# A macaron block on one core: the first feed-forward stage and the attention in one block, the first pair's fills beside the last feed-forward batch, the first pair written out

## The chip, the cores and the metric

The kernel runs on one core of a Trainium2 chip. The core has five engines with a queue of instructions each: TensorE (PE: matrix products and transposes), VectorE (DVE), ScalarE (ACT), GpSimd (POOL) and SyncE (SP, which only issues transfers here). They run beside each other and wait for each other on semaphores; each takes its own instructions strictly in order. Sixteen DMA engines move data between the chip's memory and the core's SBUF. The metric is the device time of one execution in microseconds (us); smaller is better.

## What is computed

Cut to what matters, for an input x of 4 batches x 1024 tokens x 256 features (float32):

```python
x = x + 0.5 * ffn(layernorm(x), gate_up, down)        # 4 experts, token t goes to expert t % 4
x = x + attention(layernorm(x), Wq, Wk, Wv, Wo)       # 16 heads of 128, rotary, causal softmax
x = x + 0.5 * ffn(layernorm(x), gate_up, down)        # the same weights again
```

`ffn` is silu(x @ gate) * (x @ up) @ down with 256 inner features per expert.

## The kernel before

Every product is done in three passes: each operand is split into a rounded high part and the rest as a low part (names `_hi`, `_lo`), and `passes` (L51) gives hi*hi, hi*lo, lo*hi. ACT makes most high parts, DVE or POOL the low ones.

`macaron` calls three stages one after the other, `ffn_stage` (tag `ffn1_`), `attention_stage` and `ffn_stage` (tag `ffn2_`). Each opens its own `nc.Block()`, in which each engine has one program; a block ends for all engines before the next begins. The stages talk through the chip's memory: the first writes x1 and its normalised, transposed, split form `xnt`, the attention writes x2, the last writes the output. SBUF, PSUM and the semaphores are given out per stage.

The feed-forward stage works on 4 batches k of 4 steps e (one expert's 256 tokens each; n = 4k + e). Batch 0 and batch 3 are written out, batches 1 and 2 are a hardware loop (`batches`). At step n PE does `gate_up_of(n + 2)` (24 matmuls of 256 columns) and `down_of(n)` (12); at e = 0 and 2 also `turn_in`, the transposes of the next batch's input. ACT and DVE make sigmoid, silu, `make_inner`, `inner_high`; POOL `inner_low`; DVE `add_y` adds the result to `x_out`; SP stores it, waits for the store and loads the next batch's residual into the same place (`load_residual`). In the first stage (`post` true) each result is normalised again (`result_stats`, `root_out`, `normalise_out`) and transposed a batch later by `turn_out`/`turn_out_hi`/`turn_out_lo` at step `out_step`; SP stores the batch's 2 MB of `xnt`, and ACT waits for that store before it overwrites `xo_hi`. The loop's body handles the input of batch k + 2 (`input_stats`, `normalise`, `root`) and fetches that of batch k + 3 (`fetch_input`, modulo 4), so that in batch 2 the input of a batch that doesn't exist is handled, and in batches 1 and 2 four fetches of 512 KB are not needed. The last batch's transposes run after the loop.

The attention works on 32 pairs of heads (4 batches x 8). `batches` (attention's own) is a hardware loop over pairs 0 to 30 and a written-out pair 31. The loop's body has 16 steps s; what each engine does at which step is an order written out by hand (`QKV_FILLS`, `OUT_FILLS`, `WEIGHTS`, `QK_SPLITS`). At step s of pair n PE issues the scores of step s + 1 (`scores`), turns the probabilities of step s (`turn`), adds a part of the context (`add_context`), and beside it makes queries, keys and values of pair n + 1 (`fill`, 12 fills of 12 matmuls of 256 columns, into two banks `ps_f`) and the output products (`fill_out`, 8 of 6 matmuls). DVE makes the rotary products of a fill (`products`), POOL their sum (`rotate`), SP moves halves across partitions (`shift`: two transfers, a wait for the first, a third), ACT makes `qk_high`, POOL `qk_low`. At steps 0 to 3 the body finishes the context of the pair before, and its first four output products (w < 4, at steps 0, 2, 5, 6) also belong to the pair before. For pair 0 these work on zeroed tiles (DVE's memsets, L1214 to L1225).

Ahead of the loop stands a prologue: SP loads weights, `xt`, rotary tables, mask; DVE scales the query weights (`scale_q`), ACT and POOL split the weights (`w_hi`, `w_lo`), PE does the 12 fills of pair 0 in two banks, and the engines above follow. ps_t, ps_g, ps_u, ps_y are the feed-forward stage's four pairs of PSUM banks; ps_s (5), ps_f (2) and ps_c (1) are the attention's.

Of the kernel before, what the change touches and what calls it, by code (L numbers as in the profile page):

```python
# [11 lines left out]

# [12 lines left out]
P = 128  # L25
# [37 lines left out]
def ffn_stage(nc, tag, src, dst, gate_up, down, ident, xnt):  # L63

    post = xnt is not None
    with ExitStack() as ctx:
        def sb(name, shape, dt=F32):
            return ctx.enter_context(nc.sbuf_tensor(tag + name, shape, dt))

        def ps(name, shape):
            return ctx.enter_context(nc.psum_tensor(tag + name, shape, F32))

        def signal(name):  # L80
            return ctx.enter_context(nc.semaphore(tag + name))

        gu_raw = sb("gu_raw", [P, E, KT, 2 * I])
        gu_hi = sb("gu_hi", [P, E, KT, 2 * I], F32R)
        gu_lo = sb("gu_lo", [P, E, KT, 2 * I], F32R)
        dn_raw = sb("dn_raw", [P, E, KT, D])
        dn_hi = sb("dn_hi", [P, E, KT, D], F32R)
        dn_lo = sb("dn_lo", [P, E, KT, D], F32R)
        idn = sb("idn", [P, P])
        x_in = sb("x_in", [P, NCH, E, D])  # L90
        xn = sb("xn", [P, NCH, E, D])
        xt_hi = sb("xt_hi", [P, KT, E, NCH, P], F32R)
        xt_lo = sb("xt_lo", [P, KT, E, NCH, P], F32R)
        x_out = sb("x_out", [P, NCH, E, D])
        xn_out = sb("xn_out", [P, NCH, E, D])
        xo_hi = sb("xo_hi", [P, KT, S], F32R)
        xo_lo = sb("xo_lo", [P, KT, S], F32R)
        mhalf = sb("mhalf", [P, E])

        stats = sb("stats", [P, NCH, E, 6])  # L100
        mv = sb("mv", [P, NCH, E, 2])
        var = sb("var", [P, NCH, E])
        minus_mean = sb("minus_mean", [P, NCH, E])
        rstd = sb("rstd", [P, NCH, E])
        shift_in = sb("shift_in", [P, NCH, E])
        o_stats = sb("o_stats", [P, 2, NCH, 6])
        o_mv = sb("o_mv", [P, 2, NCH, 2])
        o_var = sb("o_var", [P, 2, NCH])
        o_minus_mean = sb("o_minus_mean", [P, 2, NCH])
        o_rstd = sb("o_rstd", [P, 2, NCH])  # L110
        o_shift = sb("o_shift", [P, 2, NCH])
        sig = sb("sig", [P, 2, CH])
        silu_g = sb("silu_g", [P, 2, CH])
# [596 lines left out]
def bank(kind, idx, m, final=False):  # L710


    if final:
        return idx % 2
# [744 lines left out]
```

## Time and profile before

| | us |
|---|---|
| median of 3 runs | 2140.13 |
| lowest and highest | 2138.3, 2140.7 |
| profiled execution, its own time | 2139.55 |
| span of its trace | 2137.8 |

| engine | busy, share of the span |
|---|---|
| PE | 95% |
| DVE | 78% |
| ACT | 62% |
| POOL | 51% |

Shares of the span say little here, since 90% of it is the loop over pairs. What is asked of the profile is where the stages meet: a table of busy times by 20 us stretches, the list of who waited for whom in the stretch between the stages, and each engine's instructions in order of time. In a line of the timeline the first number is the start, the second the time it took (of several merged instructions, all of them), then engine, line, operation, what is written and read, and in brackets the idle time before it and what ended that.

### The profile page before, as it was taken

To read this page: it belongs to the slowest core of one execution; us is meant where nothing else is said; L and a number is where in the kernel's file an instruction comes from. 1 tells how busy PE (TensorE), PEld (TensorE's weight loads), DVE (VectorE), ACT (ScalarE), POOL (GpSimd) and SP (SyncE) were. 2 spreads that over 40 slices of the span, in tenths; PEclk is the share of its full clock that TensorE was granted. 3 is DMA by queue.
4 is the path that set the end of the run, shared out by engine and by line. 5 is a ranking of instruction groups with operands and counts; after the bars stand their busy time and mean duration, and the time that the engine had idled before them with its cause. 6 is when DMAs were issued, how large, how long until landed. Compare 5 with 4: busy or idle time off the path is not lost. (4 is left out here: it accounts for less than half of the span.)

```text
span 2137.8 us, 48080 instructions
## 1 busy us (share of the span) xinstructions
PE 2040.3 (95%) x14448; PEld 1903.0 (89%) x14448; DVE 1663.1 (78%) x3908; ACT 1325.3 (62%) x3239; POOL 1099.6 (51%) x1080
## 2 busy tenths in 40 slices
PE   6849999999999999999999999999999999999868
PEld 6848999999999999999999999999999999998768
DVE  7856887777777887888777777788788877777676
ACT  6725666666666666666666666666666666666554
POOL 4436555555555555555555555555555555554143
PEclk9979999999999999999999999999999999999979
DMA  5562111111313111111312111111221111111064
GB/s 188 199 228 76 45 38 48 49 37 42 88 49 88 49 44 47 44 43 38 88 52 71 44 49 49 49 49 44 85 81 44 41 49 47 37 44 49 11 200 146
DMA packets 107682, 147.97 MB, mean 69 GB/s; under 512 B 10752, under 2 KB 71808, under 8 KB 106752
## 3 DMA queue, kind: packets, MB, share of 16 engines
q1 hardware_dynamic: 104768, 137.08, 22.7%
q10 hardware_dynamic: 2880, 10.49, 1.4%
q8 instruction: 15, 0.25, 0.1%
q14 instruction: 19, 0.16, 0.0%
HBM read 76.22 MB, written 20.97 MB: 45 GB/s over the span
## 5 line engine op out<-in xcount | busy, mean ns | idle before, releaser
L1031 ACT ACTIVATE probs<-ps_s,neg_max 128x512 f32<-128x512 f32 (+3 forms) x768 | 442.8, 585 | 243.7 <-DVE neg_max L1141 243.7
L1038 ACT ACTIVATE pt_hi<-ps_s 128x512 fp32r<-128x512 f32 (+3 forms) x768 | 349.2, 493 | 361.2 <-PE ps_s L1303 360.9
L1148 DVE TENSOR_TENSOR pt_lo<-ps_s,pt_hi 128x512 fp32r<-128x512 f32 (+3 forms) x768 | 403.2, 553 | 206.6 <-ACT pt_hi L1038 200.9
L963 POOL TENSOR_TENSOR qk_lo<-qk_raw,qk_hi 128x512 fp32r<-128x512 f32 x256 | 327.4, 1290 | 457.5 <-ACT qk_hi L1015 457.5
L1303 PE MATMUL ps_s<-idn,probs 128*128 128x128 f32 x2304 | 338.7, 274 | 2.5 <-ACT probs L1031 2.4
L1295 PE MATMUL ps_s<-qk_hi 128*128 128x512 f32 (+3 forms) x768 | 283.0, 368 | 1.9 <-DVE pt_lo L1148 1.0
L1314 PE MATMUL ps_c<-pt_hi,v_hi 128*128 128x512 f32 (+3 forms) x776 | 272.3, 351 | 11.5 <-DVE pt_lo L1148 11.5
L1303 PEld LDWEIGHTS ps_s<-idn,probs 128*128 128x128 f32 x2304 | 266.3, 140 | 16.9 <-ACT probs L1031 3.8
L1314 PE MATMUL ps_c<-pt_lo,v_hi 128*128 128x512 f32 (+3 forms) x776 | 268.8, 346 | 0.0
L1314 PE MATMUL ps_c<-pt_hi,v_lo 128*128 128x512 f32 (+3 forms) x776 | 268.6, 346 | 0.0
L1295 PE MATMUL ps_s<-qk_lo,qk_hi 128*128 128x512 f32 (+3 forms) x768 | 267.3, 348 | 0.0
L1295 PE MATMUL ps_s<-qk_hi,qk_lo 128*128 128x512 f32 (+3 forms) x768 | 265.1, 345 | 0.0
L969 POOL TENSOR_TENSOR v_lo<-v_raw,v_hi 128x1024 fp32r<-128x1024 f32 x64 | 153.9, 2405 | 156.0 <-ACT v_hi L1021 156.0
L1174 DVE SCALAR_TENSOR_TENSOR x<-ps_f,rden,x 128x256 f32<-128x256 f32 x520 | 225.9, 476 | 8.0 <-PE ps_f L1283 7.8
L1122 DVE TENSOR_TENSOR prod_a<-ps_f,cs 128x512 f32<-128x512 f32 x256 | 176.0, 688 | 40.5 <-PE ps_f L1267 34.1
L956 POOL TENSOR_TENSOR qk_raw<-prod_a 128x256 f32<-128x256 f32 x256 | 189.2, 739 | 10.4 <-POOL qk_lo L963 6.9
L1141 DVE CUSTOM_DVE_ANT_0 ps_s<-ps_s,msk,neg_part 128x128 f32<-128x128 f32 (+3 forms) x256 | 141.8, 554 | 65.7 <-PE ps_s L1295 59.6
L957 POOL TENSOR_TENSOR rot<-prod_b 128x256 f32<-128x256 f32 x256 | 189.4, 740 | 0.0
L1314 PEld LDWEIGHTS ps_c<-pt_hi,v_hi 128*128 128x128 f32 x776 | 147.2, 190 | 31.4 <-DVE pt_lo L1148 16.3
L1123 DVE TENSOR_TENSOR prod_b<-ps_f,cs 128x512 f32<-128x512 f32 x256 | 174.3, 681 | 0.0
L1133 DVE TENSOR_REDUCE neg_part<-ps_s 128x1 f32<-128x512 f32 x256 | 173.0, 676 | 0.0
L1283 PE MATMUL ps_f<-w_hi_o,ctx_hi 128*128 128x256 f32 x520 | 163.5, 314 | 3.2 <-DVE ctx_lo L1153 2.7
(120 smaller groups left out, 5739.7 us busy)
## 6 DMA issues: line engine op xcount, KB each, us to landing
qk_raw<-rot SPq DMA_DIRECT2D x256, 128.0 KB, 2.3
qk_raw<-qk_raw SPq DMA_DIRECT2D x128, 128.0 KB, 2.2
raw_q<-in_L_attn_Wq_dram SPq DMA_DIRECT2D x34, 256.0 KB, 2.5
raw_k<-in_L_attn_Wk_dram SPq DMA_DIRECT2D x34, 256.0 KB, 2.5
raw_v<-in_L_attn_Wv_dram SPq DMA_DIRECT2D x33, 256.0 KB, 2.6
raw_o<-in_L_attn_Wo_dram SPq DMA_DIRECT2D x32, 256.0 KB, 2.7
x<-x SPq DMA_DIRECT2D x16, 512.0 KB, 3.8
ffn_x_in<-in_L_attn_x_dram ACTq DMA_DIRECT2D x10, 512.0 KB, 4.8
```

The lines of the kernel that those rows point to most:

```text
L956: pool.tensor_tensor(qk_raw[:, kind, 0, cols], prod_a[:, idx % 2, 0], prod_a[:, idx % 2, 1], ALU.subtract)
L957: pool.tensor_tensor(rot2[:, g % 2, 256 * (t % 2):256 * (t % 2) + 256], prod_b[:, idx % 2, 0], prod_b[:, idx % 2, 1], ALU.add).then_inc(ro ...
L963: pool.tensor_tensor(qk_lo[:, kind, h, toks], qk_raw[:, kind, h, toks], f(qk_hi[:, kind, h, toks]), ALU.subtract).then_inc(qk_lo_done, 1)
L1031: act.activation(probs[:, s % 2, CH * c:CH * c + k], ps_s[:, score_bank(ci), 0:k], ACT.Exp, bias=neg_max[:, s % 4:s % 4 + 1], scale=-1.0 i ...
L1038: act.activation(pt_hi[i // 4][:, 4 * c:4 * c + k // P, P * (i % 4):P * (i % 4) + P], ps_s[:, score_bank(ci), 0:k].rearrange("p (j q) -> p ...
L1122: dve.tensor_tensor(prod_a[:, idx % 2], pair, cs[:, t], ALU.mult)
L1123: dve.tensor_tensor(prod_b[:, idx % 2], pair, cs[:, t, ::-1], ALU.mult).then_inc(prod_done, 1)
L1148: dve.tensor_tensor(pt_lo[i // 4][:, at[0], at[1]], ps_s[:, score_bank(ci), 0:k].rearrange("p (j q) -> p j q", q=P), f(pt_hi[i // 4][:, at ...
L1174: last = dve.scalar_tensor_tensor(out=x[:, t], in0=ps_f[:, bank("o", w, n, final), D * u:D * u + D], scalar=rden[:, h, t:t + 1], in1=x[:, ...
L1295: last = pe.matmul(ps_s[:, score_bank(ci), 0:k], q, kk, start=j == 0, stop=j == 2)
L1303: last = pe.transpose(ps_s[:, score_bank(ci), P * j:P * j + P], probs[:, s % 2, CH * c + P * j:CH * c + P * j + P], idn[:, :])
L1314: last = pe.matmul(ps_c[:, first:], a, b, start=j == 0 and m == 0, stop=j == final and m == 2)
```

## The change

It builds the first feed-forward stage and the attention as one block, with one program for each engine: the feed-forward program, with calls into the attention's prologue, and then the attention's. Five things come with it:

1. Every tile has a fixed place (`PLACES`, `place`). The attention's tiles lie over those of the feed-forward stage, except `w_hi`, `w_lo`, `axt_*`, `ax`, `rot2`, `msk`, which are its own. The eight PSUM banks are shared: the first four fills of pair 0 go to the banks of `ps_t`, the next to `ps_f` (which are ps_g[0] and ps_u[0]). Nothing is zeroed.
2. The feed-forward loop over batches is written out in both feed-forward stages, without the input work of batches that don't exist (`k + 2 < B`, `k + 3 < B`).
3. SP issues the attention's loads (`loads`) at the start of batch 2, the second weights at step 1 of batch 3, and `shift(0, e)` at each step e of batch 3. DVE scales the first query weights at step 1 of batch 2. The weights' splits are at (2,1), (2,2), (2,3) on ACT and (2,2), (2,3), (3,0) on POOL.
4. In batch 3 each step has two of the eight query and key fills on PE, two `products` on DVE, two `rotate` on POOL. The four value fills follow the last `down_of`. `qk_high` of the first half is on ACT at step 3. The last `turn_out` is split: banks 0 and 1 after the value fills, banks 2 and 3 in step 0 of pair 0.
5. Pair 0 is a third kind of body, "first", written out: no `add_context` at steps 0 to 3, no `fill_out`/`add_out` for w < 4, and waits that keep it off tiles which the feed-forward stage still uses. The loop runs over pairs 1 to 30.

The diff, cut to its core and without regard to indentation:

```diff
-        def batches(eng, body):
-            body(0)
-            with eng.Fori(1, B - 1) as k:
-                body(k)
-            body(B - 1)
...
+        for k in range(B):
             for e in range(E):
                 n = E * k + e
+                if att and k == 2 and e == 0:
+                    sp.wait_ge(xn_done, 2 * B)
+                    sp.wait_ge(dn_lo_done, E)
+                    sp.wait_ge(xnt_stored, 32 + XNT_STORED_CREDIT)
+                    sp.sem_inc(sp_own, 1)
+                    ahead["loads"]()
...
+                if att and is_last(k):
+                    if e == 1:
+                        ahead["second_weights"]()
+                    ahead["shift"](0, e)
...
-                sp.wait_ge(xnt_stored, 32 * (B + 3) + XNT_STORED_CREDIT)
...
-                    if e in (0, 2) and not is_last(k):
+                if e in (0, 2) and k + 2 < B:
                         root(k + 2, e // 2)
+                if att and (k, e) in WEIGHT_LO:
+                    ahead["weight_first"](WEIGHT_LO[k, e])
+                if att and is_last(k):
+                    for idx in (2 * e, 2 * e + 1):
+                        ahead["rotate"](0, idx)
...
-                    if e == 3 and not is_last(k):
-                        fetch_input((k + 3) % B, 1, 2 * k + 6)
+                if e == 3 and k + 3 < B:
+                    fetch_input(k + 3, 1, 2 * k + 6)
...
+                if att and is_last(k) and e == E - 1:
+                    for kind in range(2):
+                        ahead["qk_high"](0, 0, kind, 0, None)
...
+        if att:
+            for idx in range(2):
+                ahead["v_copy"](0, idx)
+            for n in range(3, 5):
+                ahead["weight_first"](n)
             normalise_out(E * B - 1, E - 1)
+            for idx in range(2, 4):
+                ahead["v_copy"](0, idx)
             act.wait_ge(xnt_stored, 32 * (B - 1) + XNT_STORED_CREDIT)
-            turn_out_hi(B, range(4))
+            turn_out_hi(B, range(2))
+            att["rest"]["act_turn"] = lambda: turn_out_hi(B, range(2, 4))
...
+                if att and (k, e) == QUERY_SCALED:
+                    ahead["scale_q"](0)
+                if att and is_last(k):
+                    for idx in (2 * e, 2 * e + 1):
+                        ahead["products"](0, idx)
-                    if chunk is not None:
+                if chunk is not None and k + 2 < B:
...
+                if att and is_last(k):
+                    for at in (2 * e, 2 * e + 1):
+                        if at < 2:
+                            pe.wait_ge(xt_lo_done, 4 * k + 3 + at)
+                        elif at in (4, 5):
+                            pe.wait_ge(inner_done, E * B - 1 + INNER_DONE_CREDIT)
+                        ahead["fill_ahead"](at)
...
+        if att:
+            for at in range(8, 12):
+                ahead["fill_ahead"](at)
+            turn_out(B, range(2), (xo_lo_done, 4 * B - 5))
...
-            with eng.Fori(0, NPAIR - 1) as n:
+        def pairs(eng, body):
+            body(0, 0, "first")
+            with eng.Fori(1, NPAIR - 1) as n:
...
+        def skipped(w, kind):
+            return kind == "first" and w < 4
...
+                if kind_of_body == "first" and s == 0:
+                    rest["pe_turn"]()
+                if kind_of_body == "first" and s == 4:
+                    pe.wait_ge(rest["y_added"], B * E)
-                    if i % 4:
+                if i % 4 and not (kind_of_body == "first" and s < 4):
                         add_context(n, h, i)
...
-            for t in (pt_hi[1][:, :, :], pt_lo[1][:, :, :]):
-                dve.memset(f(t), 0.0).then_inc(zeroed, 1)
```

At step 0 of pair 0 ACT and DVE have `act_turn` and `dve_turn` in the same way; at step 4 ACT waits for all stores of `xnt` and DVE for all stores of x1, since `pt_hi[1]` and `pt_lo[1]` lie over `xo_hi`/`xo_lo` and `x_out`/`xn_out`. The scores that use banks 0 and 4 (`ps_t`) first wait for `xo_lo_done`. ACT's program after the feed-forward part is: exps of step 0, `qk_high` of the second half, the pairs. POOL's is: `w_lo` of the second q and k, `qk_low` of the second half, the pairs.

## Rows read from the trace of the kernel before

**Rows 1.** Busy times of one 20 us stretch, granted clock, DMA share, GB/s.

```profile
core 0: us, PE busy (x) PEld busy (x) DVE busy (x) ACT busy (x) POOL busy (x), PEclk, DMA share, GB/s
...
120.00:140.00 20.00, 2.78 (x11) 1.98 (x11) 8.45 (x7) 4.84 (x6) 2.54 (x2) 0.50 0.72 223
```

**Rows 2.** Waits, 115 to 180 us: total, times, longest.

```profile
PE ps_f L1267 <- DMA xt_lo<-xnt: 15.5, 1, 15.5
```

**Rows 3.** scale_q by line: count, duration ns min/median/max, first and last start.

```profile
L1111 DVE TENSOR_SCALAR raw_q<-raw_q x33: 417/417/546, 134.0 to 1937.4; 128x512 f32<-128x512 f32 x33
```

**Rows 4.** PE's timeline: gate_up 14, a fill, two contexts, three of pair 1.

```profile
95.60 0.36 PE L603 MATMUL ffn_ps_g<-ffn_xt_hi,ffn_gu_hi 128*128 128x256 f32 x1 [1.27 <-DVE ffn_inner L490]
...
169.28 0.57 PE L1267 MATMUL ps_f<-xt_hi,w_hi_q 128*128 128x256 f32 x1 [3.29 <-POOL w_lo_q L938]
...
176.10 0.40 PE L1314 MATMUL ps_c<-pt_hi,v_hi 128*128 128x512 f32 x1
...
176.34 0.40 PE L1314 MATMUL ps_c<-pt_lo,v_hi 128*128 128x512 f32 x1
...
229.88 0.29 PE L1267 MATMUL ps_f<-xt_hi,w_hi_q 128*128 128x256 f32 x1
...
231.34 0.36 PE L1283 MATMUL ps_f<-w_hi_o,ctx_hi 128*128 128x256 f32 x1
...
240.74 0.28 PE L1267 MATMUL ps_f<-xt_hi,w_hi_k 128*128 128x256 f32 x1
```

**Rows 5.** DVE's timeline in batch 2, and scale_q of pair 0's body.

```profile
82.05 2.09 DVE L478 TENSOR_TENSOR ffn_xo_lo<-ffn_ps_t,ffn_xo_hi 128x512 fp32r<-128x512 f32 x2
...
89.05 1.40 DVE L419 BATCH_NORM_STATS2 ffn_stats<-ffn_x_in 128x6 f32<-128x256 f32 x4
...
198.81 0.42 DVE L1111 TENSOR_SCALAR raw_q<-raw_q 128x512 f32<-128x512 f32 x1
```

**Rows 6.** ACT's timeline: unneeded normalise, last transposes.

```profile
89.68 2.07 ACT L318 ACTIVATE ffn_xn<-ffn_x_in,ffn_shift_in,ffn_rstd 128x256 f32<-128x256 f32 x4
...
119.61 1.99 ACT L344 ACTIVATE ffn_xo_hi<-ffn_ps_t 128x512 fp32r<-128x512 f32 x2 [1.48 <-DMA xnt<-ffn_xo_lo]
```

**Rows 7.** POOL's timeline in the prologue: rotate, qk_low, the third weight.

```profile
153.75 0.72 POOL L956 TENSOR_TENSOR qk_raw<-prod_a 128x256 f32<-128x256 f32 x1 [3.15 <-DMA qk_raw<-rot]
...
162.42 2.53 POOL L963 TENSOR_TENSOR qk_lo<-qk_raw,qk_hi 128x512 fp32r<-128x512 f32 x2 [2.76 <-ACT qk_hi L1015]
...
167.85 1.30 POOL L938 TENSOR_TENSOR w_lo_q<-raw_q,w_hi_q 128x512 fp32r<-128x512 f32 x1
```

**Rows 8.** SP's own queue: store and reload, the loads, one shift.

```profile
85.05 0.40 SPq L202 DMA_DIRECT2D ffn_x_out<-in_L_attn_x_dram  x1
...
95.67 1.24 SPq L226 DMA_DIRECT2D x<-ffn_x_out  x1
...
104.70 0.41 SPq L202 DMA_DIRECT2D ffn_x_out<-in_L_attn_x_dram  x1
...
130.52 0.40 SPq L837 DMA_DIRECT2D raw_q<-in_L_attn_Wq_dram  x1
...
137.93 1.00 SPq L837 DMA_DIRECT2D raw_o<-in_L_attn_Wo_dram  x1
...
156.61 0.46 SPq L850 DMA_DIRECT2D qk_raw<-qk_raw  x1
...
158.86 0.46 SPq L854 DMA_DIRECT2D qk_raw<-rot  x1
```

**Rows 9.** DMA issues: KB, median us to landing; then one 5 us stretch.

```profile
qk_raw<-rot SPq DMA_DIRECT2D x256, 128.0 KB, 2.3
...
raw_q<-in_L_attn_Wq_dram SPq DMA_DIRECT2D x34, 256.0 KB, 2.5
...
xnt<-ffn_xo_lo SPq DMA_DIRECT2D x3, 1024.0 KB, 8.4
...
75.00:80.00 5.00, 5.00 (x45) 5.00 (x44) 4.85 (x20) 3.18 (x6) 2.89 (x4) 1.00 1.00 366
```

More of the change, by code:

```diff
@@ L912, in _, with main @@
                 load_raw(w, 1)
-            for g in range(4):
-                shift(0, g)
+        def main():
             for n, w in enumerate(W_FIRST[3:]):
@@ new lines, in vector_program, with tensor_program, bank_free, fill @@
+        return {"scale_q": scale_q, "products": products, "main": main}
+    def tensor_program(pe):
+        def bank_free(n, kind, idx):
+            at = FILLS.index((kind, idx)) - 2
+            before, j = FILLS[at]
+            back = 1 if at < 0 else 0
+            if before == "o":
+                pe.wait_ge(out_added, 8 * (n - back) + j + 1 + OUT_ADDED_CREDIT)
+            elif before == "v":
+                pe.wait_ge(v_raw_done, 4 * (n + 1 - back) + j + 1)
+            else:
+                pe.wait_ge(prod_done, 8 * (n + 1 - back) + QK_ORDER.index((before, j)) + 1)
+        def fill(m, kind, idx):
+            out = fill_bank(kind, idx, m)
+            if kind == "v":
+                for u in range(2):
+                    t = 2 * idx + u
@@ L1397, in _ @@
-            pe.wait_ge(const_in, 32)
+                last.then_inc(v_filled, 1)
+                return
+            for two in range(2):
+                n = 0
+                for kt in range(KT):
+                    cols, toks = slice(P * two, P * two + P), slice(256 * idx, 256 * idx + 256)
+                    for w, a in passes(w_hi[kind][:, kt, cols], w_lo[kind][:, kt, cols], xt_hi[:, kt, toks], xt_lo[:, kt, toks]):
+                        last = pe.matmul(out[:, 256 * two:256 * two + 256], w, a, start=n == 0, stop=n == 5)
+                        n += 1
@@ new lines, in fill_ahead @@
+        def fill_ahead(at):
+            kind, idx = QKV_ORDER[at]
+            if kind == "q" and idx in (0, 2):
+                pe.wait_ge(xt_in[idx // 2], 32)
+            if idx == 0:
+                pe.wait_ge(w_lo_done, "qkv".index(kind) + 1)
+            if at in (2, 3) or at >= 6:
+                before, j = QKV_ORDER[at - 2]
+                if before == "v":
+                    pe.wait_ge(v_raw_done, j + 1)
+                else:
+                    pe.wait_ge(prod_done, QK_ORDER.index((before, j)) + 1)
+            fill(0, kind, idx)
```

2037 lines of the change are left out of this document (1043 added, 994 removed).

## The prediction, made before the changed kernel was run

> **What bounds the kernel now.** I read three views in this order. First the count of scale_q, which runs once a pair: 33 executions [rows 3], of which the last 31 belong to pairs 0 to 30, from 198.81 [rows 5] to 1937.4 [rows 3]. That is 1738.6 us for 30 pairs, 57.95 us a pair. The change leaves these bodies alone, so the loop is a constant and only its two ends can move. Second the busy times: from 120 to 140 us PE is busy for 2.78 of 20 us at a granted clock of 0.50 (1.2 GHz), while the DMA engines are busy for 0.72 of the time [rows 1]. PE ends the feed-forward stage's products, and then there is a chain of small steps: the last normalisation, the last transposes, the stores of xnt, the end of the block, the loads, the splits of weights, and the wait of 15.5 us for xt [rows 2]. The reader is to see here a latency chain, not work. Third the timelines, for two anchors on PE: S, the start of gate_up_of(14) in batch 3, at 95.60, and Q, the first query fill in the body of pair 1, at 229.88 [rows 4]. Behind Q both kernels do the same up to the last stage. So the change is worth what it takes from Q, and a little at the end.
>
> From S to Q are 134.3 us. What PE must do in them is far less: 2 gate_ups of 24 matmuls and 4 downs of 12, 12 fills of 12, some transposes, and pair 0. Twelve matmuls of 256 columns take 1.46 us (229.88 to 231.34 [rows 4]).
>
> **Batch 2.** In both feed-forward stages the input work of a batch that doesn't exist goes: on DVE two times 1.33 us of statistics and some 0.5 us of means [rows 5], on ACT two times 1.97 us of normalising [rows 6]. The four fetches of 512 KB go too. What comes is scale_q(0), 0.42 us [rows 5], at step 1, and this is the first place where I expect the change to hurt. SP issues the loads when its queue gets there: it has to have reloaded the last residual of batch 2, at 85.05 [rows 8]. That reload stands behind a store that stands behind 2 MB of xnt and a fetch that now goes; 512 KB at 366 GB/s [rows 9] are 1.4 us, so I take 83.0, with the first load at 83.5. It lands 2.5 us later [rows 9], scale_q ends at 86.4, and DVE, which now begins turn_out_lo at 82.05 [rows 5], begins it 4.4 us later. Behind the waiting scale_q stand turn_out_lo, add_y(9) and, through them, turn_out on PE. Of this the statistics at step 2 (1.33 and 0.5, on DVE) give back 1.8 and ACT's shorter order some 0.6. So S moves from 95.6 to 97.6. Bounds: 94.1 (the load comes in time, and PE's idle time of the batch goes) and 100.
>
> **Batch 3, engines alone.** On PE each of steps 0 and 1 is a gate_up (2.9), two fills (2.9) and a down (1.4), step 2 begins with two fills: fill 5 ends at S + 17.2 = 114.8, which I call T. DVE has in step 2 two products of 1.2 us each (as long as a pass over 512 columns takes, 0.6, twice), two turn_out_lo of 1.0 each [rows 5], add_y, statistics and two more turn_out_lo: it is free for products 6 at T + 6.8, ends products 7 at T + 9.3, and gives the last variance at T + 11.6 and scale_q(1) at T + 12. POOL then has root_out (1.0), two qk_low (1.3 each) and the third weight (1.3) [rows 7], which is what Q's fill of pair 1's queries in step 0 of pair 0 waits for: T + 16.6 = 131.4. Before, that fill began at 169.28 [rows 4].
>
> **Batch 3, SP's queue.** This is the second place, and I think the one that ends last. The loads are ten DMAs of 4.25 MB in all. Their issue takes about as long as in the prologue, 130.52 to 138.93, one small load less [rows 8]: 83.5 to 91.3. At 366 GB/s [rows 9] the bytes take 11.6 us, to 95.5. The store of step 0 stands behind them, and SP waits for it before it reloads. From there I add what the trace has: 9.0 us from a store behind xnt to its reload (95.67 to 104.70 [rows 8], 7.6 without the fetch that goes), 3 to 4 for the others. SP comes to batch 3 at 114.7 and to shift(0, 0) at 115.2. A shift takes 2.25 us to its third transfer (156.61 to 158.86 [rows 8]) and this lands 2.3 us later [rows 9]: 119.9. rotate 4 waits for it, and in before's prologue it did the same for 3.15 us [rows 7]. By the engines alone rotate 4 would start at T + 1.3 = 116.1, so products 6 begin at 121.4 by the queue and 121.6 by the engines: the two chains meet here. The next shift comes after another store and three weight loads: it lands at 124.8, so rotate 6 and 7 end at 127.7, root_out(15) at 128.8, qk_low at 131.4, the third weight at 132.7. SP then issues shift(0, 2), at 126.8 the 2 MB of xnt of batch 2, the last store, and shift(0, 3) behind them. The xnt store lands 8.4 us after its issue [rows 9], at 135.4. ACT waits for that before the last transposes (as it did for 1.48 us [rows 6]); its wait now holds back, on ACT, the exps of step 0, the second half's qk_high, and all of pair 0. The fourth shift lands at 137.5, just before ACT asks for it.
>
> **Pair 0.** From 135.4: two turn_out_hi to 137.4, DVE's turn_out_lo to 138.4, the maxima of step 0, a table load and the exps to 140.6, qk_high to 141.7, exps of step 1 to 142.3, two more turn_out_hi to 144.3 and turn_out_lo to 145.4. The scores of step 3 wait for the first of these (bank 0). So the first key fill, at step 3, is at 148. In pair 1 it is at 240.74 [rows 4], 47.1 us before the next Q (229.88 + 57.95 = 287.8). Of these 47.1 us pair 0 leaves out six context matmuls of step 3 (0.24 us each for 512 columns [rows 4], less for the short ones, 0.9 in all) and the output products w = 2 and 3 (1.4): 44.8. Q = 148 + 44.8 = 192.8, for 229.88: 37.1 us gained. The removed steps ahead of that (18 context matmuls, w = 0 and 1, all memsets) are in cover of the waits and give nothing of their own.
>
> **The rest.** The last stage loses the unneeded work in its batch 2, where PE is nearly busy all the time: I take 0.4 us, between 0 and 1.5. The block's end between stages goes with the chain above. Written-out code instead of loops has no row of its own: pairs in the loop keep 57.95 us whatever their number [rows 3], and I take nothing, between -1 and +2. The fixed map I cost at nothing too. The PE clock: with idle time like that before 169.28 [rows 4] PE comes to pair 0 at 0.50 as it did in 120 to 140 [rows 1]; its few fills there, 1.46 us each at full clock, take twice as long, inside waits. If they don't fit, 0 to 3 us.
>
> Sum against the profiled execution's own 2139.55: 2139.55 - 37.1 - 0.4 = 2102.0. The profiled one is 0.6 below the median of the three, so I leave it there.
>
> **Two rules of the skill.** The loads go out from SP while ACT's and SP's other transfers run, and the trace shows that the 16 engines are then full at 366 GB/s [rows 9]. The Trainium skill, "DMA: Bandwidth & Descriptors", section "Issuing engines are not separate DMA queues", says the same of any issuing engine: they interleave on the same 16. By that rule it would not help to put the loads on ACT's queue, and the bytes cost the same; it speaks against this change, since the loads are taken from a quiet stretch and put in a full one. The Trainium skill, "Runtime: NRT & Kernel Launch", section "Instruction fetch mechanics", says that a taken branch breaks the prefetch, so that a loop written out would be faster by a stall for each turn; no row here shows such a stall, and I give it nothing.
>
> **The rivals.**
> A (forecast, 0.46): the two late places are as above; 2102, its own range 2097 to 2107.
> B (0.22): SP's queue is not what ends last. The transfers overlap better than my sum of them, and the engines' chain alone sets pair 0: the fill at 131.4, and from it 10.6 us to the first key fill (as in pair 1, 229.88 to 240.74 [rows 4]; the waits of the transposes take the place of the contexts left out) and 44.8 on: Q at 186.8, 43.1 gained, 2096. For it: before's transfers are seen to land 2.3 us after issue [rows 9] as soon as nothing is ahead of them. Against it: 2 MB of xnt still stand ahead of the fourth shift. If the load of the query weights is early too, 2093.
> C (0.22): the queue is later still. Each reload waits for all bytes ahead, and 4.25 MB of loads meet the xnt of batch 1; 4 to 8 us more on SP, and ACT's wait at step 4 for the last xnt stores, issued after 145.4 and so landed at 151 or later, costs 1 to 2: Q 6 to 10 later, 2108 to 2112.
> D (0.05): the overlap does not happen as written. PE takes its instructions in order, so a fill that waits (for xt, for a bank) stops batch 3 as well; then only the 15.5 us wait for xt [rows 2] and some 8 us of skipped work in pair 0 go (24 context matmuls, at most 0.24 us each, and 24 of the output, 0.12): 2116.
> E (0.04), the other side: the new map makes the loop slower. Tiles that lay apart now lie elsewhere, and if VectorE's and GpSimd's passes slowed each other, DVE would become the bound of a pair. DVE is the second busiest, 78% of the span, so its passes would have to grow by over a fifth before a pair grows; from 37.5 / 31 = 1.2 us a pair the gain is gone, and at 2 us a pair it is 2102 + 62 = 2164. Against it: no row shows a pass whose time depends on its place.
> F (0.01): within 0.2% of before.
>
> **The range.** A with B and C, 2093 to 2112, holds nearly 0.9; cut by the tail of each it is about 0.8. A run of this kernel can tell about 0.2% (4.3 us) from no change. Faster: A, B, C, D, 0.95. Same 0.01. Slower 0.04.
>
> **What would show it.** Right: scale_q(0) at 86, with DVE idle some 4 us before it; gate_up_of(14) at 97 to 98; SP at shift(0, 0) near 115; rotate 4 and 6 released by a DMA; the last turn_out_hi released by the store of xnt near 135; Q near 193; 57.95 us a pair as before. For B: Q near 187 and no idle time that ends on a shift or on xnt. Wrong in kind: another time per pair, or fills of batch 3 released by DMA.

## The result, and the profile after

The changed kernel takes 2115.11 us (median; 2114.21 to 2115.64), the kernel before 2140.41 us on the same chip: ratio 0.988, 95% interval 0.9865 to 0.9894. That is 25.3 us less. I had forecast 2102.0 with a range of 2093 to 2112. The direction and the places of the waits were right, the gain was two thirds of what I had summed, and the time lies 3 us above the range. The profiled spans are 2137.8 and 2113.0 us.

From the page of the changed kernel: the busy times, and the queue that ScalarE issues on, which moves 6.29 MB for 10.49 MB before (four fetches of 512 KB less in each feed-forward stage):

```profile
span 2113.0 us, 47384 instructions
PE 2031.4 (96%) x14400; PEld 1896.4 (90%) x14400; DVE 1640.6 (78%) x3849; ACT 1316.0 (62%) x3222; POOL 1094.7 (52%) x1072
...
q10 hardware_dynamic: 1728, 6.29, 0.9%
```

TensorE's busy time is 9 us less than before (2040.3); the rest of the gain is idle time removed. The rate of the loop, from the group of scale_q (count, duration, first and last start), answers to [rows 3]:

```profile
L1202 DVE TENSOR_SCALAR raw_q<-raw_q x33: 414/416/427, 87.3 to 1912.2; 128x512 f32<-128x512 f32 x33
```

The start 30 executions before the last is at 172.71, so 30 pairs take 1739.5 us, 57.98 a pair where it was 57.95. The loop is the constant that I took it for. The last stage, from its first load on SP's queue to the end, is 104.96 us (before: 104.50, from 2033.30). So the gain is all ahead of Q: 229.88 became 204.50, 25.4 us. PE's timeline with the two anchors and what stands between them, after [rows 4]:

```profile
101.01 0.28 PE L666 MATMUL ps_f<-ffn_xt_hi,ffn_gu_hi 128*128 128x256 f32 x1
...
145.61 0.45 PE L1392 MATMUL ps_s<-qk_hi 128*128 128x128 f32 x1 [2.47 <-DVEq L1314]
...
147.03 0.41 PE L1359 MATMUL ps_f<-xt_hi,w_hi_q 128*128 128x256 f32 x1
...
157.98 0.36 PE L1359 MATMUL ps_f<-xt_hi,w_hi_k 128*128 128x256 f32 x1 [1.39 <-DVE prod_b L1217]
...
204.50 0.29 PE L1359 MATMUL ps_f<-xt_hi,w_hi_q 128*128 128x256 f32 x1
```

101.01 is S (before 95.60), 145.61 the first scores of attention (before 165.06), 147.03 the fill for pair 1's queries (before 169.28), 157.98 the first key fill in pair 0 (before 182.79), 204.50 Q. The 25.4 us are made up (each rounded) of -5.4 up to S, +24.9 from S to the first scores, +5.4 from there to the key fill, +0.6 from there to Q. The first place where I had expected the change to hurt, DVE in batch 2, and the clock there:

```profile
87.26 0.43 DVE L1202 TENSOR_SCALAR raw_q<-raw_q 128x512 f32<-128x512 f32 x1 [6.55 <-DMA raw_q<-in_L_attn_Wq_dram]
...
core 0: us, PE busy (x) PEld busy (x) DVE busy (x) ACT busy (x) POOL busy (x), PEclk, DMA share, GB/s
85.00:90.00 5.00, 1.21 (x6) 1.03 (x7) 2.74 (x4) 0.08 (x1) 0.00 (x0) 0.58 0.89 274
90.00:95.00 5.00, 5.00 (x34) 5.00 (x33) 4.16 (x9) 3.84 (x6) 0.00 (x0) 0.73 0.99 364
```

The load was issued at 83.70. scale_q ends DVE's idle time of 6.55 us, and TensorE, with 1.21 us of work in the stretch, is granted 0.58 and, in the next 5 us, 0.73 of its clock. SP's queue in the second place, and how long the transfers take that stand there (the rows with KB are DMA issues with us from issue to landing, of 91 to 92, 106 to 107 and 114 to 115 us):

```profile
83.70 0.38 SPq L913 DMA_DIRECT2D raw_q<-in_L_attn_Wq_dram  x1
...
90.78 0.49 SPq L913 DMA_DIRECT2D raw_o<-in_L_attn_Wo_dram  x1
91.39 1.02 SPq L248 DMA_DIRECT2D x<-ffn_x_out  x1
100.62 0.37 SPq L217 DMA_DIRECT2D ffn_x_out<-in_L_attn_x_dram  x1
...
106.62 1.45 SPq L248 DMA_DIRECT2D x<-ffn_x_out  x1
113.76 0.39 SPq L217 DMA_DIRECT2D ffn_x_out<-in_L_attn_x_dram  x1
114.26 0.41 SPq L248 DMA_DIRECT2D x<-ffn_x_out  x1
119.66 0.38 SPq L217 DMA_DIRECT2D ffn_x_out<-in_L_attn_x_dram  x1
...
120.66 0.53 SPq L926 DMA_DIRECT2D qk_raw<-qk_raw  x1
...
137.08 0.43 SPq L245 DMA_DIRECT2D xnt<-ffn_xo_lo  x1
...
x<-ffn_x_out SPq DMA_DIRECT2D x1, 256.0 KB, 9.1
...
xnt<-ffn_xo_lo SPq DMA_DIRECT2D x1, 1024.0 KB, 6.9
x<-ffn_x_out SPq DMA_DIRECT2D x1, 256.0 KB, 7.0
...
x<-ffn_x_out SPq DMA_DIRECT2D x1, 256.0 KB, 5.3
```

Each store of a result (L248) is small, 256 KB; those of n = 8, 10 and 11 land 9.1, 7.0 and 5.3 us after their issue, and each reload (L217) waits for its store. Ahead of the first stand the 4.25 MB of loads, ahead of the second the 2 MB of xnt. Ahead of the third stands only a reload of 256 KB, and behind such a reload the store of n = 9 took 3.6 us, as did that of n = 11 in early_q and split_loads; why it took 5.3 here is not shown. From 91.39 to 120.66 SP's stream waits for nothing but transfers. So SP comes to the first shift (L926) at 120.66 and to the store of batch 2's xnt at 136.5 and 137.08. Who waited for these, on POOL and ACT, answering to [rows 6, 7]:

```profile
126.81 0.74 POOL L1040 TENSOR_TENSOR qk_raw<-prod_a 128x256 f32<-128x256 f32 x1 [3.99 <-DMA qk_raw<-rot]
...
134.64 0.72 POOL L1040 TENSOR_TENSOR qk_raw<-prod_a 128x256 f32<-128x256 f32 x1 [4.06 <-DMA qk_raw<-rot]
...
137.41 2.52 POOL L1047 TENSOR_TENSOR qk_lo<-qk_raw,qk_hi 128x512 fp32r<-128x512 f32 x2
139.88 0.71 POOL L292 TENSOR_TENSOR ffn_o_rstd<-ffn_o_var,ffn_mhalf 128x2 f32<-128x2 f32 x1
...
140.90 1.09 ACT L366 ACTIVATE ffn_xn_out<-ffn_x_out,ffn_o_shift,ffn_o_rstd 128x256 f32<-128x256 f32 x2 [3.58 <-POOL ffn_o_shift L294]
...
143.33 1.07 ACT L379 ACTIVATE ffn_xo_hi<-ps_s 128x512 fp32r<-128x512 f32 x1 [0.38 <-DMA xnt<-ffn_xo_lo]
```

Both first shifts hold POOL for 4 us each; its two qk_low (137.41) then stand ahead of the last root_out (139.88), ACT waits for that 3.58 us, and when it comes to the turning of the last result, the store of batch 2 has landed only 0.38 us later.

### The profile page after: what moved, and what is told of

It is laid out like the page before. It is cut to its first block and busy times, and to the rows that moved or that the text cites. A ratio compares the mean times of both kernels' runs of the same rounds, so it can differ in the third digit from the quotient of the medians.

```text
span 2113.0 us, 47384 instructions
## 1 busy us (share of the span) xinstructions
PE 2031.4 (96%) x14400; PEld 1896.4 (90%) x14400; DVE 1640.6 (78%) x3849; ACT 1316.0 (62%) x3222; POOL 1094.7 (52%) x1072
## 3 DMA queue, kind: packets, MB, share of 16 engines
q10 hardware_dynamic: 1728, 6.29, 0.9%
## 5 line engine op out<-in xcount | busy, mean ns | idle before, releaser
L1411 PE MATMUL ps_c<-pt_hi,v_hi 128*128 128x512 f32 (+3 forms) x768 | 268.8, 350 | 11.7 <-DVE pt_lo L1242 11.7
```

The source lines that it names most:

```text
L1411: last = pe.matmul(ps_c[:, first:], a, b, start=j == 0 and m == 0, stop=j == final and m == 2)
```

## The experiments

The kernel before, run beside each group on the same chip, took 2140.41 us beside the changed kernel, 2138.03 beside unroll_only, early_q, shift_act and both, 2139.21 beside pair0_only, sa_credits, both2 and both3, and 2140.94 beside the other four. So times in us of different groups can't be set side by side, nor against an expectation written in us; the ratios can, and the third column puts each ratio on 2140.41 us (the ratio isn't that of the medians, so the changed kernel's 2115.11 stands there as 2114.7). To compare traces I use a third anchor, A, the start of gate_up_of(8), which lies ahead of all that the edits move and still shifts between 60.99 and 62.79 from kernel to kernel; Q - A takes that out.

| kernel | ratio to before (95%) | ratio x 2140.41 | A | S | first scores | key fill | Q | Q - A |
|---|---|---|---|---|---|---|---|---|
| before | 1 | 2140.4 | 60.99 | 95.60 | 165.06 | 182.79 | 229.88 | 168.9 |
| unroll_only | 0.9985 (0.9975 to 0.9994) | 2137.2 | 62.55 | 94.99 | 162.84 | 180.94 | 228.01 | 165.5 |
| pair0_only | 0.9981 (0.9972 to 0.9990) | 2136.3 | 62.79 | 97.46 | 166.62 | 179.32 | 225.62 | 162.8 |
| after | 0.9880 (0.9865 to 0.9894) | 2114.7 | 61.74 | 101.01 | 145.61 | 157.98 | 204.50 | 142.8 |
| split_loads | 0.9882 (0.9867 to 0.9897) | 2115.2 | 61.84 | 100.81 | 146.21 | 157.88 | 204.40 | 142.6 |
| early_q | 0.9872 (0.9856 to 0.9889) | 2113.0 | 61.09 | 93.68 | 143.79 | 155.72 | 202.22 | 141.1 |
| no_late | 0.9860 (0.9845 to 0.9875) | 2110.4 | 61.30 | 100.19 | 144.03 | 153.79 | 200.33 | 139.0 |
| no_tail | 0.9863 (0.9848 to 0.9878) | 2111.1 | 61.16 | 99.90 | 140.63 | 151.71 | 198.61 | 137.5 |
| both | 0.9866 (0.9850 to 0.9883) | 2111.7 | 62.62 | 95.25 | 140.10 | 152.45 | 198.96 | 136.3 |
| shift_act | 0.9857 (0.9840 to 0.9873) | 2109.8 | 61.70 | 100.90 | 139.48 | 151.02 | 197.53 | 135.8 |
| queue_only | 0.9842 (0.9829 to 0.9856) | 2106.6 | 61.82 | 101.15 | 138.73 | 151.10 | 197.62 | 135.8 |
| sa_credits | 0.9853 (0.9839 to 0.9866) | 2108.9 | 61.70 | 100.73 | 137.04 | 150.36 | 196.58 | 134.9 |
| both3 | 0.9839 (0.9826 to 0.9853) | 2105.9 | 61.25 | 93.84 | 132.52 | 150.59 | 196.71 | 135.5 |
| both2 | 0.9841 (0.9828 to 0.9855) | 2106.4 | 61.09 | 93.73 | 135.59 | 148.04 | 194.56 | 133.5 |

The last stage is between 102.7 and 105.0 us in the ten kernels made from the changed one and in that itself, though their last stage is the same code; so a difference of spans of 2 us says nothing by itself, and I argue by Q - A. Each Q - A is that of one execution, and the one profiled isn't always a middle one: both2's took 2101.28 us, the shortest of its five (median 2104.18), both3's 2106.29 (median 2106.15).

My theory at the start: SP's queue ends last. The rivals: the late load of the query weights (S) does, or the engines do.

**The parts of the change that are no overlap.** unroll_only writes out the feed-forward loops and trims them:

```diff
-            body(0)
-            with eng.Fori(1, B - 1) as k:
-                body(k)
-            body(B - 1)
+            for k in range(B):
+                body(k)
...
-                    if e in (0, 2) and not is_last(k):
-                        root(k + 2, e // 2)
+                    if e in (0, 2) and k + 2 < B:
+                        root(k + 2, e // 2)
```

> The kernel before with only the feed-forward loops written out and the input work of batches that do not exist left out (the same results are computed). My forecast had 1.5 us or less of PE's idle time in batch 2 of the first stage and 0.4 in the last: 2138.2 to 2139. Rival: PE's products alone set both stages, so nothing (2140), or a loss of 0.5 in the last stage, as its 104.5 and 105.0 us in the two traces have it.

Measured: 2134.46 us, ratio 0.9985, which is 2137.2 on the scale of the table, 3.2 us less than before where I had expected 1.1 to 1.9. S - A goes from 34.6 to 32.4, so 2.2 us are given back up to S (I had 1.8 and 0.6), and Q - A is 3.4 us less. The last stage is 104.23 us. So the trimming is worth some 3 us ahead of attention, by the anchors and by the ratio, and nothing that can be seen at the end.

pair0_only writes out pair 0 and leaves the stages apart:

```diff
+            body(0, 0, "first")
-            with eng.Fori(0, NPAIR - 1) as n:
+            with eng.Fori(1, NPAIR - 1) as n:
...
+                if skipped(w, kind_of_body):
+                    return
...
-                    if i % 4:
+                    if i % 4 and not (kind_of_body == "first" and s < 4):
```

> The kernel before with one part of the change alone: pair 0 of attention is written out and leaves out the contexts of steps 0 to 3, the first four output fills and the memsets of the buffers that these read; the stages stay apart, with their own fills at the start. Theory 'PE sets the pace of pair 0': the left-out matmuls (about 8 us of TensorE) shorten the pair by as much, time 2132. Rival 'the chain of scores, maxima, exponentials and turns sets its pace': half of that or less, 2136 to 2138. If it is 2132, the overlap itself brought only about 17 us of the 25 us of the change.

Measured: 2135.54 us, ratio 0.9981: 4.1 us less, 2136.3 on the scale of the table. That is half of the 8 us of TensorE left out, and so the rival's case. The anchors say more. Q - A is 6.1 us less: the first scores to the key fill take 12.7 us instead of 17.7, the key fill to Q 46.3 instead of 47.1. PE's timeline of pair0_only (in the kernel before the first two stand at 165.06 and 182.79):

```profile
166.62 0.30 PE L1297 MATMUL ps_s<-qk_hi 128*128 128x128 f32 x1 [0.99 <-issue]
...
179.32 0.35 PE L1269 MATMUL ps_f<-xt_hi,w_hi_k 128*128 128x256 f32 x1 [0.45 <-DVE prod_b L1128]
...
225.62 0.29 PE L1269 MATMUL ps_f<-xt_hi,w_hi_q 128*128 128x256 f32 x1
```

I had put these two the other way round: 0 us ahead of the key fill (in cover of waits) and 2.3 us behind it.

**The two late places.** early_q takes the first load forward by two steps (72.14 for 83.70), shift_act gives the two first shifts to ACT's queue, both does both and puts the last root_out ahead of the two qk_low on POOL:

```diff
                 sp.dma_start(by_token(dst, k)[:, :, e], x_out[:, :, e]).then_inc(stored, 16)
+                if att and k == 1 and e == 2:
+                    sp.wait_ge(xn_done, 2 * B)
+                    ahead["first_load"]()
```

> The changed kernel with one transfer moved: SP issues the load of the first query weights at step 2 of batch 1, behind that step's store, instead of first of the loads at step 0 of batch 2, so that DVE's 6.55 us wait in scale_q has no cause. The rest of SP's queue stays. Theory A (SP's queue and the bytes on it set when the shifts land, and they set pair 0): the start of gate_up_of(14) moves 4 to 5 us forward, but the first shift is still issued near 120, so the time is 2113.5 to 2115. Theory B (the batch's engines set it, the stall of scale_q is carried to the end): 2110 to 2111.

```diff
-                    ahead["shift"](0, e)
+                    if e > 1:
+                        ahead["shift"](0, e)
...
+                if att and is_last(k) and e == 1:
+                    ahead["shift_start"](0)
...
+                if att and is_last(k) and e == 2:
+                    ahead["shift_end"](0)
+                    ahead["shift_start"](1)
```

> The changed kernel with the first two shifts of pair 0 issued by ACT (two transfers at the end of step 1 and in step 2 of batch 3, the third of each a step later) instead of by SP behind its stores and reloads. Theory A (SP's queue): the first shift is issued near 112 instead of 120.7, rotate 4 starts when its products are there (near 121), rotate 6 too, the store of batch 2's xnt is issued near 128 instead of 136.5, and the time falls by 6 to 9 us, to 2106 to 2109. Theory B (engines): by less than 2 us. In neither does the 6.55 us wait of scale_q change.

> The two edits together, and on POOL root_out(15) ahead of the two qk_low instead of behind them. Theory A: with the shifts off SP, the engines' chain comes into play, so the two edits together give more than their sum: 10 to 13 us, 2102 to 2105, until ACT's wait for the store of batch 2's xnt ends last. Theory B: 4 to 6 us, all of it from the scale_q stall, 2109 to 2111.

early_q: 2109.98 us, which looks like theory B (2110 to 2111), but beside a kernel before of 2138.03 it is a ratio of 0.9872, 2113.0 on the scale of the table, near theory A's 2113.5 to 2115, and its interval overlaps that of the changed kernel. S comes 7.3 us earlier, at 93.68, scale_q waits for nothing, and Q only 2.3 us earlier. ACT's timeline shows where it went:

```profile
112.19 2.03 ACT L383 ACTIVATE ffn_xo_hi<-ps_s 128x512 fp32r<-128x512 f32 x2 [5.10 <-DMA xnt<-ffn_xo_lo]
```

ACT comes to the turning of batch 2's result, asks for the store of batch 1's xnt, and waits 5.1 us. SP issued that store at 104.66 and 105.07, behind its waits for the stores of n = 8 and 9, hardly earlier than in the changed kernel (105.31 and 106.15), and it takes 7.1 us to land. In the changed kernel the same step of ACT (118.98) waits for PE instead. SP's queue itself did not follow S: its first shift is at 119.12 for 120.66.

shift_act: 2106.81 us, Q - A 6.9 us less with S where it was. By the ratios (0.9857 for 0.9880) the gain is 4.9 us, under the 6 to 9 expected, and the intervals just overlap; queue_only, sa_credits, both2 and both3, which all have these shifts on ACT too, lie at 0.9839 to 0.9853 (both, which also has them there, at 0.9866, for a reason given below). On POOL and ACT:

```profile
111.51 0.53 ACTq L1099 DMA_DIRECT2D qk_raw<-qk_raw  x1
...
122.83 0.73 POOL L1049 TENSOR_TENSOR qk_raw<-prod_a 128x256 f32<-128x256 f32 x1
...
137.22 1.96 ACT L380 ACTIVATE ffn_xo_hi<-ps_s 128x512 fp32r<-128x512 f32 x2
```

The shift goes out at 111.5 instead of 120.7, rotate 4 and 6 no longer wait for a DMA, and SP, free of both shifts, issues the store of xnt at 129.0 instead of 136.5. By the anchors that is the larger part of my miss, and it was on SP's queue.

both: 2107.94 us, ratio 0.9866, Q - A 136.3, no better than shift_act: theory A, 10 to 13 us, missed. ACT's row names the cause, and it is of my own making:

```profile
116.00 0.47 ACTq L1112 DMA_DIRECT2D qk_raw<-rot  x1
...
117.87 1.97 ACT L384 ACTIVATE ffn_xo_hi<-ps_s 128x512 fp32r<-128x512 f32 x2 [7.34 <-issue]
...
137.83 1.96 ACT L384 ACTIVATE ffn_xo_hi<-ps_s 128x512 fp32r<-128x512 f32 x2 [3.67 <-DMA xnt<-ffn_xo_lo]
```

The third transfer of the shift (L1112) waits on ACT for the first, which shares the DMA engines with the xnt of batch 1; ACT does nothing for 7.34 us, and PE waits 5.12 us for it. Behind that, the turning of the last result waits 3.67 us for the store of batch 2's xnt.

**The queue put right.** both2 mends these two places of both (shift_end of the first shift behind the inner_high; the store of xnt ahead of the shifts of the second half); both3 also posts VectorE's starting credits ahead of its last turn_out_lo; queue_only is both2 without the early load; sa_credits is shift_act with the early credits.

```diff
+                    if e == 2:
+                        store_turned()
                     if e == 1:
                         ahead["second_weights"]()
...
+            ahead["credits"]()
             turn_out_lo(B, range(2))
```

> The kernel 'both' (2107.9 us) with two orders changed: the last transfer of the shift of q is issued by ScalarE only behind its first turn_out_hi and inner_high of batch 3 (in 'both' that issue held ScalarE from 110.5 to 117.9 us and TensorE waited 5.1 us for it), and the two stores of the turned batch 2 stand on SyncE's queue ahead of the shift of the second half instead of behind it. Theory 'queue order holds the end of the feed-forward stage': TensorE's wait of 5.1 us goes, ScalarE's 3.67 us wait on the store goes, the loop starts 6 us earlier than in 'both', 2102. Rival 'the bytes themselves are late, whatever the order': the waits move to another transfer and the time is 2106 to 2108.

> both2 (2104.2 us, loop start 194.6) without the early load of the first query weight: the shifts on ScalarE's queue, the stores of turned batch 2 ahead of the second shifts, the last root ahead of the low parts. It tells how much the late start of the fills (S 7 us later) costs once the queue no longer binds. Theory 'the fills bind once the queue is mended': loop start 199 to 200, 2109. Rival 'the chain of the last result binds in both': loop start 196, 2105.5.

both2: 2104.18 us (2101.28 to 2107.28), Q - A 133.5, the least of all, in the shortest of its executions. queue_only: 2106.46 us, Q - A 135.8. Beside them the kernel before took 2139.21 and 2140.94, so these are 2106.4 and 2106.6 on the scale of the table. PE's and ACT's rows of both2:

```profile
93.73 0.36 PE L682 MATMUL ps_f<-ffn_xt_hi,ffn_gu_hi 128*128 128x256 f32 x1
...
135.59 0.44 PE L1427 MATMUL ps_s<-qk_hi 128*128 128x128 f32 x1 [2.78 <-DVEq L1349]
...
194.56 0.29 PE L1394 MATMUL ps_f<-xt_hi,w_hi_q 128*128 128x256 f32 x1
...
114.09 1.07 ACT L388 ACTIVATE ffn_xo_hi<-ps_s 128x512 fp32r<-128x512 f32 x1 [4.93 <-DMA xnt<-ffn_xo_lo]
...
133.29 1.99 ACT L388 ACTIVATE ffn_xo_hi<-ps_s 128x512 fp32r<-128x512 f32 x2 [0.65 <-DMA xnt<-ffn_xo_lo]
```

The last wait for the store of xnt is 0.65 us, where both had 3.67, and Q comes 4.4 us earlier than in both, not 6: the theory on the order of the queue holds in part. So does its rival, since at 114.09 ACT again waits 4.93 us for the xnt of batch 1, as in early_q. queue_only's Q (197.62) lies between its two theories (199 to 200, and 196). By Q - A it is level with shift_act (135.8 both), so with S late its three edits on top of that (the xnt order, the root_out first, the later shift_end) show no gain there; by the ratios it is 0.9842 for 0.9857, with intervals that overlap, so a gain of up to some us isn't excluded. The early load, which moves S by 7.4 us, is worth 2.3 us of Q - A here and 1.6 us in early_q, with ratios (0.9841 and 0.9842) that can't be told apart. The 2 us are seen in one trace each and are not shown by the times.

> shift_act (2106.8 us) with the starting credits on the semaphores of VectorE posted before its last two lo parts of the turned-out batch 3 instead of after them. Theory 'the wait that I missed is on the path': the first scores of attention, which waited 1.98 us for that credit, start 2 us earlier and the fill of pair 1 behind them too, and the start of the loop comes 2 us earlier: 2104.8. Rival 'another wait stands right behind': the first exponentials still come after ScalarE's turn_out_hi and TensorE waits there instead, 2106.8.

> both2 with the credits of VectorE early, as in sa_credits. Theory 'the missed wait is on the path': 2 us below both2 (2100 if that is 2102), with the first scores behind the last fill of pair 0 without a wait for VectorE. Rival: the same as both2.

sa_credits: 2107.18 us, ratio 0.9853 for 0.9857; both3: 2106.15 us, 0.9839 for 0.9841. Neither is faster. In the traces the first scores come 2.4 and 3.1 us earlier, and then PE waits inside pair 0 (both3's timeline):

```profile
137.54 0.63 PE L668 MATMUL ps_s<-idn,ffn_xn_out 128*128 128x128 f32 x4 [2.05 <-DVE ffn_xo_lo L545]
...
142.84 0.69 PE L1438 MATMUL ps_s<-idn,probs 128*128 128x128 f32 x2 [2.23 <-ACT probs L1151]
```

The wait on DVE's credit that I had missed was real, 2.47 us at 145.61, but another stands behind it: the second half of the turning needs xo_lo from DVE, the exponentials stand behind turn_out_hi on ACT. The theory of both expectations isn't borne out. both3's Q - A is 2.0 us more than both2's, though the two ratios are level. About 1 us of it is there before the credits act (its PE waits 3.86 us at 117.51, for 2.86 us in both2), and the two profiled executions are unlike each other: 2101.28 us is the shortest of both2's five, 2106.29 the second longest of both3's. The rest is not explained.

**The end of the feed-forward stage.** Two kernels leave part of the computation out: no_tail the whole turning of batch 3's result, no_late its second half.

```diff
                 act.wait_ge(xo_turned, 4 * k - 3 + j)
+                if k == B and j in (2, 3):
+                    act.sem_inc(xo_hi_done, 1)
+                    continue
                 act.activation(xo_part(xo_hi, j), ps_t[j % 2][:, :], ACT.Copy).then_inc(xo_hi_done, 1)
```

> The changed kernel (2115.1 us) leaving out part of the computation: the turning of batch 3's normalised result (16 groups of transposes on TensorE, four hi parts on ScalarE, four lo parts on VectorE), with the waits that belong to it; its stores stay and write the parts of batch 2 again. Theory 'the end of the feed-forward stage stands ahead of attention's first scores on three engines': the first scores start when the low parts of q and k are there, about 140.0 instead of 145.6, the first pair loses its two groups of turning and their clock loss, and the loop starts about 8 us earlier, 2107. Rival 'the low parts and the shifts would hold it anyway': scores at 143, the loop 3 to 4 us earlier, 2111.

> The changed kernel leaving out only the second half of that turning (the two groups that stand inside step 0 of pair 0). Theory as for no_tail: the first scores stay at 145.6, steps 0 to 3 of pair 0 lose 2.5 us, 2112.5. Rival 'these steps are bound by fills and exponentials': same as the changed kernel, 2115.

no_tail: 2110.39 us, Q - A 5.3 us less, between its two theories (8, and 3 to 4). no_late: 2110.35 us, Q - A 3.7 us less, of which 2.6 us are between the first scores and the key fill (9.8 us for 12.4), where it was expected. By the anchors and the ratios (0.9863 and 0.9860) the turning costs some 4 to 5 us in the changed kernel, and no_tail with all of it gone is no faster than no_late. With no_tail goes also ACT's wait for the store of batch 2's xnt, on which my sum had pair 0 hang; the time is still 8 us and more above the forecast, so the larger part of the miss is ahead of both.

**The bytes of the loads.** split_loads sends 1.5 of the 4.25 MB one expert later:

```diff
+                if att and k == 2 and e == 1:
+                    ahead["late_loads"]()
```

> The changed kernel with the second half of the normalised input, the mask and the first output weight (1.5 MB of the 4.25 MB) loaded one expert later, behind the store and reload of n = 8. Theory 'bytes ahead of it hold the store of n = 8, but the later stages of the queue are set by the stores of batch 1 and by y_added': the reload of n = 8 comes at 97 instead of 100.6, shift(0, 0) stays at 120 to 121, time the same, 2115. Rival 'the backlog runs through to the shifts': shift(0, 0) at 117.5, time 2112.

Measured: 2114.52 us, ratio 0.9882, Q - A as after. SP's queue:

```profile
87.26 1.03 SPq L250 DMA_DIRECT2D x<-ffn_x_out  x1
96.62 0.37 SPq L217 DMA_DIRECT2D ffn_x_out<-in_L_attn_x_dram  x1
...
99.82 0.81 SPq L250 DMA_DIRECT2D x<-ffn_x_out  x1
106.64 0.37 SPq L217 DMA_DIRECT2D ffn_x_out<-in_L_attn_x_dram  x1
...
121.09 0.52 SPq L928 DMA_DIRECT2D qk_raw<-qk_raw  x1
```

The reload of n = 8 comes 4.0 us earlier (96.62 for 100.62) and the first shift at 121.09, both as expected, but not for the reason that the expectation gives. The 1.5 MB now stand ahead of the store of n = 9, which waits 6.8 us where it waited 3.7, and its reload comes 1.8 us later than in the changed kernel (106.64 for 104.82). The wait was moved within SP's queue and not taken out of it. So the run shows that the place of these bytes in the queue decides nothing; whether fewer bytes ahead of batch 3 would bring the shift forward, no run tests.

## Why the prediction was wrong in size

By its own steps:

- The loop is a constant: right, 57.98 us a pair.
- scale_q(0) holds DVE: right in kind, mis-sized. The load was issued at 83.70 (83.5) but landed in 3.6 us, not 2.5 [rows 9], with the other 4 MB issued right behind it (I take it that they share the engines; no run has this load alone there); DVE began turn_out_lo at 87.60. S moved by 5.4 us, not by 2.0. The lower clock on the way back, 0.58 and 0.73, was no term of my sum. The 1.8 and 0.6 us given back are real (unroll_only, 2.2). But this term cost little: early_q takes it away entirely and gains 1.6 us of Q - A.
- SP's queue ends last: right, and here is the step that failed, the time at which SP gets through the stores ahead of shift(0, 0). The end of the loads' issue was right (91.3). Then I took the bytes' end at 95.5 (83.5 and 11.6 are 95.1). The store of n = 8 landed at 100.5, 5.0 us later. From there to SP's entry into batch 3 the record has 19.2 us and the trace 19.6 (100.5 to 120.15), so nearly all of the error lies in that landing. The row of the stretch:

```profile
84.00:100.00 16.00, 11.21 (x80) 11.03 (x81) 11.30 (x23) 7.54 (x13) 4.22 (x5) 0.79 0.90 311
```

These 16 us move 4.98 million bytes: the loads are 4.25 x 1024 x 1024 = 4.46 million and not the 4.25 that 11.6 us stand for, and the reload ahead of them and the store itself add 0.52. At 366 GB/s that is 13.6 us, 2.0 more than I had. The other 2.4 are the rate, 311 GB/s and not 366 (217, 308 and 242 in the first three stretches of 2 us). SP stood at shift(0, 0) at 120.66 for 115.2. The shift itself took 1.4 us longer than summed, so rotate 4 was released at 126.81 for 119.9, 6.9 us late. The store of xnt was issued at 136.50 for 126.8, landed 6.8 us later where the sum has 8.6, and released ACT's row at 143.33 for 135.4, 7.9 us late. shift_act removes 6.9 us of Q - A by moving two shifts off this stream alone. In the changed kernel two chains meet at ACT's row: the one over root_out on POOL, which hangs on the same shifts, reaches it 0.38 us before the store has landed.

- From that landing to the key fill: 14.7 us for 12.6. The root_out that I had put ahead of the qk_low stands behind them on POOL, and the credit that PE waits for stands behind turn_out_lo on DVE. Both are orders in the code that I had not followed. Neither is shown to cost what its row shows: queue_only has the root_out first and is level with shift_act by Q - A, and the early credits gave nothing that the times show.
- Pair 0 from the key fill to Q: 46.5 us for 44.8. pair0_only shows 46.3 without any overlap, so the 2.3 us of PE work that my sum takes off there is worth 0.8. Ahead of the key fill, where I gave the left-out work nothing, it is worth 5.0 us in pair0_only. In the changed kernel the turning takes part of that place.
- Sum of the misses at Q: 7.9 + 2.1 + 1.7 = 11.7 us (192.8 against 204.50). The last stage: 0.4 us forecast, none found. Behind Q the changed kernel takes 0.6 us more than before, not less. Together 12.7 of the 12.9 us between 2102.0 and the profiled execution's 2114.92. The low clock in which PE comes to pair 0 was forecast and is there: 0.50 from 145 to 150 us.
- Of the rivals C came nearest: the queue later still, with the time 3 us above C's 2112. I had given it 0.22 and let the range end at its end, so its own error had no room. Its 4 to 8 us more on SP are what happened (5.5 at the shift), but Q came 11.7 us later and not its 6 to 10. B is ruled out by the rows that wait for qk_raw and xnt, D by the fills at 103.89 and 115.41, which run inside batch 3, and E by 57.98 us a pair.
- The rule on issuing engines (the Trainium skill, "DMA: Bandwidth & Descriptors", section "Issuing engines are not separate DMA queues"). I had drawn from it that moving the loads to ACT's queue would not help, and no run moves them. That transfers of SP and ACT share the engines, as it says, shows in both2: a 128 KB transfer that ACT issues beside the 2 MB of xnt on SP takes 7.8 us to land where such a one takes 2.2 elsewhere. The section also says that issuing from several engines saves only the time that the issuing takes. That doesn't fit shift_act, and the measurement decides: the six 128 KB transfers of the two shifts take 3.2 us of SP's stream to issue, and moving them to ACT gains 6.9 us of Q - A, since on SP they stand behind waits for earlier stores.

Settled: that the shifts on SP's queue ended last (shift_act, and the later kernels with its edit), the size of pair 0 (pair0_only) and of the trimming (unroll_only). Open: how much of the late queue is due to the number of bytes that the loads put on it, the 2 us by which the last stage varies between kernels, and whether both3 and both2 differ at all. both2 beats both kernels: ratio 0.9841 with an interval of 0.9828 to 0.9855 that lies below the changed kernel's 0.9865 to 0.9894.

## What to carry to other kernels

When stages are laid over each other, write out the order of the queue that issues the transfers, with what each entry waits for, and take the landing time of a small store from what stands ahead of it in bytes (of 1024 x 1024 to the MB, with the transfers around it counted), not from its median. A step with two waits in it (a shift whose third transfer waits for the first) belongs on a stream that has nothing urgent behind it: two of them taken off SP's stream brought 6.9 us of Q - A here, and in the wrong place on ACT's stream one held that engine for 7.3 us. Moving bytes from one entry of the queue to the next only moves the wait (split_loads). And an anchor made earlier is worth only what the next wait leaves of it: S 7.3 us earlier brought 1.6 us.

## What the runs showed of the hardware

- A store of 256 KB landed 2.1 us after its issue at best, 3.6 and 5.3 us behind a reload of 256 KB, 7.0 us behind 2 MB and 9.1 us behind 4.25 MB on the same queue (the changed kernel). The rate was 217, 308 and 242 GB/s in the first three stretches of 2 us of the loads and 350 to 397 GB/s from 90 to 98 us.
- From 85 to 90 us, with 1.21 us of matmuls in it behind an idle time of 6.07 us, the granted clock is 0.58, from 90 to 95 us with TensorE busy throughout it is 0.73, each a mean between 1.2 and 2.4 GHz, and from 95 to 120 us it is 1.00. In both2, where DVE doesn't wait there, it is 1.00 from 85 to 100. So a gap was paid for again by the work behind it, whose matmuls of 256 columns start 0.21 us apart until 92.5 us and 0.12 us apart afterwards; I had no term for that.
- The same prologue ended (A) between 60.99 and 62.79 us in fourteen kernels, and the last stage took 102.7 to 105.0 us: an anchor of a single profile is good to about 2 us, and the difference of two anchors of one trace is the surer measure.
